# A vision tower of layers and attention tail: two loops and a tail made into one stream with an order for each engine

## The chip, the cores and the metric

The kernel runs on one core of a Trainium2 chip. The metric is the device time of one execution in microseconds, the median of three runs. Engines are called PE (TensorE), DVE (VectorE), ACT (ScalarE), POOL (GpSimd) and SP (SyncE, which here only issues transfers).

## The reference

Four images of 32 x 128 x 128 become 4 x 256 tokens of width 128. Two transformer layers with linear attention follow, then an attention block of width 192 (12 heads of 16) and a routed transformer block of the same width. Reduced to what is computed:

```python
x = einsum('bchpwq,dcpq->bhwd', patches, conv_w) + conv_b        # 4 x 256 x 128
for i in range(2):
    q, k, v = split(_ln(x, ln1_g[i], ln1_b[i]) @ qkv_w[i])       # 8 heads of 64
    q = softmax(q, axis=-1) * scale                              # over the head's 64
    k = softmax(k, axis=-2)                                      # over the tokens
    ctx = einsum('bhnd,bhne->bhde', k, v)
    x = x + einsum('bhnd,bhde->bhne', q, ctx) @ out_w[i] + out_b[i]
    x = x + gelu(_ln(x, ...) @ ff1_w[i] + ff1_b[i]) @ ff2_w[i] + ff2_b[i]
h = _ln(x, ...) @ head_w + head_b                                # 4 x 256 x 192
# a1: attention whose softmax runs over the queries (axis=2)
h = h + (softmax(q1 @ k1.T * scale, axis=2) @ v1) @ Wo + bo
# a2, on z = layernorm(h)
e = gelu(_ln(z, r_ln_g, r_ln_b) @ r_in_w.T + r_in_b); ...        # r1 to r4: two bits a token
m = z + bits[..., 0:1] * ((softmax(q2 @ k2.T * scale) @ v2) @ wo.T + bo)
out = m + bits[..., 1:2] * (gelu(_ln(m, ...) @ fc1_w.T + fc1_b) @ fc2_w.T + fc2_b)
out = out + one_hot(indices, 3) * (out @ lra_down.T @ lra_up)    # down, sel, up
return h + out
```

## The kernel before

Tokens lie in tiles of 128 rows, two to a batch (`TPB`), and everything is done batch by batch for `B` = 4 batches. Most names are parts of the work (`k`, `kT`, `ctx`, `at.s`, `fc1`), and each engine has a program with a branch for each part. For every part PE counts `full[part]` when its result is in PSUM, and the reader counts `done[part]` when the room is free again.

There are three sections. `PRE` (line 67) is the patch product in two halves of 16 chunks and the embedding. `BODY` is one layer, and all engines run it in a hardware loop `Fori(0, L)` (lines 382, 483, 660, 952) with the same semaphores counted on. Within a layer the stages kT, ctx, qT, ctxw and att each go over all four batches before the next. The tail is `ORDER_TEXT` (line 86), one list of parts that PE, DVE, ACT and POOL all walk in the same order, each taking what is its own. It has eight attention instances, `INSTANCES`: a1 and a2 for four batches.

PSUM is four slots of 1024 columns (two banks each), given round robin in the order of the parts. `take()` (line 272) waits until the part four places earlier is done. SBUF holds images and conv weights in `big` and `mid`, which are then used again for layers and tail. The layer weights have room for one layer: SP loads the second layer's over the first's (lines 333 to 347), then fc1 and fc2 over those (L353, L354).

The scores of an attention need q and k in fp32r, in two parts (high and low), laid out so that a 64-row product gives q_hi k_hi + q_hi k_lo + q_lo k_hi. Before, DVE makes `qk_parts` from at.qk's result in three steps of 768 columns (L740, L744, L746), and PE spreads them with constant selector matrices `selr` (`a1.rep`, `a2.rep`, three units an instance, L1116). DVE (L760) or ACT (L596) copies each unit to `qk_wide`. For a2 the scores are made twice: `a2.m` (keys along the columns) for the maxima, six units an instance, and `at.s`. The maxima are set into `negmax`, transposed by 12 transposes a batch (`a2.mT`, L1128) and added to the queries by DVE (L844). A unit of `at.s` or `a2.m` is four products of 256 columns (L1071). DVE reduces each 128 x 1024 unit to its maxima (L768), and ACT takes the exponential (L560 for a1 with its sums, L567 for a2). `at.pv` multiplies with the values in one 768-column slot and DVE copies it out in one piece (L782).

ACT's tables: `load_table` (L481) is a one-column activation in front of a stage, and other loads are put where the function changes.

## Time and profile before

| | us |
|---|---|
| median of 3 runs | 404.69 (403.65 to 404.92) |
| span of the profiled execution | 402.6 |
| median less that span | 2.1 |
| PE busy | 350.5 (87%) |
| DVE busy | 269.7 (67%) |
| ACT busy | 207.8 (52%) |
| POOL busy | 91.9 (23%) |

The profiled execution's span runs from its first to its last instruction. What is around it is taken from the median of the timed runs. The strips show the course of the whole: 40 slices of 10 us, each digit the busy share in tenths, PEclk the granted clock of TensorE in tenths of 2.4 GHz.

```profile
PE   5996799989799998977577778989899989999996
...
DVE  0025679793587975589997898998887778522412
ACT  0015279625467655622865575478552855861231
...
PEclk9999699998899998999788899999999999999999
DMA  8999200010400000030000000000000000000001
```

The images and most of the weights are loaded in the first 40 us. The two layers run from 41.6 to 172 us, the tail from there. Two things recur below: the busy sum of an engine in a stretch, and the price of one instruction, read as the mean of its group or from the starts in the timeline. A fp32 product stands in the records twice.

### The profile page before, as it was taken

The numbers are of one execution on the slowest core, as the hardware profiler recorded it, in microseconds if no ns is written. First come the engines' busy times: TensorE is split into PE (matmuls) and PEld (weight loads), VectorE is DVE, ScalarE is ACT, GpSimd is POOL, SyncE is SP. The second block draws the span as 40 slices with busy tenths as digits, with TensorE's granted clock in tenths as the row PEclk, the third lists the DMA queues.
The fourth block names the chain that finished last, engine by engine and source line by source line (L and its number), as shares of the span: only waits on it lengthen the run. The fifth ranks groups of instructions, "written<-read, shape, count | busy, mean of one in ns | idle before, by whom it ended". The sixth has DMA issues, their size and how long they took to land.

```text
span 402.6 us, 7203 instructions
## 1 busy us (share of the span) xinstructions
PE 350.5 (87%) x2704; PEld 283.0 (70%) x2704; DVE 269.7 (67%) x590; ACT 207.8 (52%) x481; POOL 91.9 (23%) x149
## 2 busy tenths in 40 slices
PE   5996799989799998977577778989899989999996
PEld 2442777879677897956455565867578766879996
DVE  0025679793587975589997898998887778522412
ACT  0015279625467655622865575478552855861231
POOL 0004334645421924660010220010010000001100
PEclk9999699998899998999788899999999999999999
DMA  8999200010400000030000000000000000000001
GB/s 306 406 414 297 80 2 2 2 34 1 135 2 0 0 0 0 0 120 0 2 1 2 0 2 2 1 2 2 0 2 0 2 2 2 0 2 2 0 20 60
DMA packets 7578, 19.15 MB, mean 48 GB/s; under 512 B 1248, under 2 KB 4064, under 8 KB 7040
## 3 DMA queue, kind: packets, MB, share of 16 engines
q1 hardware_dynamic: 5392, 16.41, 11.7%
q10 hardware_dynamic: 2160, 2.38, 1.7%
q8 instruction: 18, 0.29, 0.3%
q14 instruction: 8, 0.07, 0.0%
HBM read 18.00 MB, written 0.79 MB: 47 GB/s over the span
## 4 chain that ended last, share of the span: by engine, by line
PE 56%; DVE 26%; ACT 10%; issue 5%; POOL 2%; DMA 1%; POOLq 0%; DVEq 0%
PE psum L942 10%; PE psum L913 7%; ACT big L560 6%; DVE smax L768 6%; PE psum L1204 5%; PE psum L1144 5%; PE psum L1059 4%; PE psum L1212 4%; PE psum L1024 4%; DVE qk_wide L760 2%; DVE qsum L680 2%; PE psum L1050 2%; PE psum L1071 2%; DVE stats L619 2%; PE psum L1042 2%
## 5 line engine op out<-in xcount | busy, mean ns | idle before, releaser
L942 PE MATMUL psum<-qk_wide 128*128 128x256 f32 (+1 forms) x288 | 54.6, 350 | 11.3 <-POOL qk_wide L385 6.8
L768 DVE TENSOR_REDUCE smax<-psum 128x4 f32<-128x1024 f32 x48 | 56.6, 1214 | 5.1 <-PE psum L1071 4.8
L942 PEld LDWEIGHTS psum<-qk_wide 128*128 128x128 f32 x288 | 46.8, 216 | 17.3 <-issue 10.6
L560 ACT ACTIVATE big<-psum,smax 128x256 f32<-128x256 f32 x96 | 44.0, 487 | 23.1 <-DVE smax L768 23.1
L370 POOL TENSOR_TENSOR vareps<-moments,epsilon 128x2 f32<-128x2 f32 x20 | 5.4, 272 | 157.6 <-DVE moments L624 157.5
L1071 PE MATMUL psum<-qk_wide 64*128 64x256 f32 x288 | 29.9, 312 | 7.7 <-ACT big L560 3.4
L913 PE MATMUL psum<-big,mid 128*128 128x512 f32 x64 | 29.8, 627 | 4.9 <-DMA big<-im 4.9
L1071 PEld LDWEIGHTS psum<-qk_wide 64*128 64x128 f32 x288 | 21.6, 188 | 16.9 <-issue 13.5
L1144 PE MATMUL psum<-big,mid 128*32 128x256 f32 x384 | 25.8, 423 | 3.3 <-DVE mid L777 1.5
L567 ACT ACTIVATE big<-psum 128x1024 f32<-128x1024 f32 x24 | 23.2, 1026 | 9.1 <-PE psum L1071 9.1
L913 PEld LDWEIGHTS psum<-big,mid 128*128 128x128 f32 x64 | 12.8, 203 | 20.4 <-issue 15.5
L507 ACT ACTIVATE big<-psum,nkmax 128x256 f32<-128x256 f32 x32 | 14.8, 473 | 19.6 <-DVE nkmax L668 19.6
L643 DVE COPY xs<-psum 128x256 f32<-128x256 f32 x4 | 1.7, 414 | 32.7 <-PE psum L922 32.7
L1204 PE MATMUL psum<-big,lw 96*128 96x256 f32 x96 | 22.3, 384 | 0.7 <-issue 0.3
L1144 PEld LDWEIGHTS psum<-big,mid 128*32 128x32 f32 x384 | 13.5, 120 | 13.3 <-issue 5.0
L1116 PE MATMUL psum<-qk_parts,selr 64*128 64x256 f32 x192 | 16.9, 302 | 5.3 <-ACT big L560 2.5
L560 ACT ACTIVATION_READ_ACCUMULATOR big<-psum,smax 128x1 f32 x96 | 21.0, 219 | 0.0
L1204 PEld LDWEIGHTS psum<-big,lw 96*128 96x128 f32 x96 | 17.7, 190 | 3.6 <-issue 0.7
L609 ACT ACTIVATE mid<-psum,colp 128x256 f32<-128x256 f32 x24 | 9.6, 473 | 20.0 <-PE psum L1204 20.0
L1116 PEld LDWEIGHTS psum<-qk_parts,selr 64*128 64x128 f32 x192 | 13.7, 191 | 8.2 <-ACT big L560 3.5
L395 POOL TENSOR_TENSOR big<-big,qrec 128x1024 f32<-128x1024 f32 x8 | 15.2, 1904 | 18.3 <-DVE qrec L685 17.7
L536 ACT ACTIVATE big<-psum,lc 128x256 f32<-128x256 f32 x32 | 12.6, 475 | 12.1 <-PE psum L942 12.1
(165 smaller groups left out, 764.3 us busy)
## 6 DMA issues: line engine op xcount, KB each, us to landing
big<-im SPq DMA_DIRECT2D x8, 512.0 KB, 8.1
big<-im SPq DMA_DIRECT2D x4, 1024.0 KB, 18.6
lw<-wl SPq DMA_DIRECT2D x3, 768.0 KB, 5.8
lw<-wl SPq DMA_DIRECT2D x6, 256.0 KB, 13.4
lw<-w_fc SPq DMA_DIRECT2D x2, 576.0 KB, 5.1
mid<-cw ACTq DMA_DIRECT2D x8, 128.0 KB, 8.5
a_w<-w_a SPq DMA_DIRECT2D x2, 432.0 KB, 19.5
out<-os SPq DMA_DIRECT2D x4, 192.0 KB, 1.9
```

Source lines behind the costliest of these rows:

```text
L560: last = nc.scalar.activation(probs[:, p % 2, u, r, x, :], s[:, r, x, :], ACT.Exp, bias=smax[:, p, u // G, h:h + 1], accum_out=ssum[:, b, ...
L567: nc.scalar.activation(probs[:, b % 2, u, :, :, :], slot("at.s", k).rearrange("p (r x n) -> p r x n", r=2, x=2), ACT.Exp).then_inc(done["a ...
L768: nc.vector.tensor_reduce(smax[:, q, u // G, 4 * (u % G):4 * (u % G) + 4].rearrange("p (x r) -> p r x", x=2), slot(part, k).rearrange("p ( ...
L913: last = mm(slot("conv", h)[:, 0:512], conv_w[:, k, :], image[:, h, k, :], start=(k == 0), stop=(k == KC - 1))
L942: last = mm(out_, stationary(x), moving(y), start=(n == 0), stop=(n == 2))
L1024: last = mm(s[:, D * t:D * (t + 1)], hidT[:, b, m, P * t:P * (t + 1)], w_ff2[:, m, :], start=(m == 0), stop=(m == PAIRS - 1))
L1059: last = mm(s[:, 512 * t:512 * t + E], x[:, c, P * t:P * (t + 1)], w[:, c, :], start=(c == 0), stop=(c == 1))
L1071: last = mm(s[:, at:at + N], qk_wide[rows_, z, stationary + 2 * g + x, P * t:P * (t + 1)], qk_wide[rows_, z, moving + 2 * g + x, :], start ...
L1116: last = mm(s[:, N * x:N * (x + 1)], selr[at, x % 2, kind + o, :], qk_parts[at, o, u, :], start=(o == 0), stop=(o == 1))
L1144: last = mm(s[32 * j:32 * j + 32, N * g:N * (g + 1)], av[:, TPB * b + t, 4 * g + j, :], probs[:, p % 2, G * t + g, j % 2, j // 2, :], star ...
L1204: last = mm(s[:, N * m:N * (m + 1)], fc1w[:, c, P * (3 * u + m):P * (3 * u + m + 1)], xT[:, b, c, :], start=(c == 0), stop=(c == 1))
L1212: last = mm(s[:, 512 * t:512 * t + E], hid2T[:, m, P * t:P * (t + 1)], fc2w[:, m, :], start=(m == 0), stop=(m == HM - 1))
```

## The change

The layers and the tail become one stream, and each engine gets an order of its own: `PE_TEXT`, `ACT_TEXT`, `DVE_TEXT`, `POOL_TEXT`, `SP_TEXT`. The hardware loops are gone: layer parts carry an index 0 to 7 for (layer, batch). Parts of layer 1 of one batch stand beside layer 0 of another and beside the tail of a third, and the first layer's parts stand between the patch products. PSUM is eight banks, and each part's bank is written in `PE_TEXT` (`q:0@0`); 29 kinds take one bank and the others two. `at.pv` and `scale` are three units each. SBUF is laid out anew so that the weights of both layers are resident, with double or triple buffers for layer tiles. In front of its scores a q or k part isn't multiplied with selectors: SP copies its rows into `qk_wide` with twelve transfers from SBUF to SBUF, 32 rows each (one more for a2 where zeros must be put back). ACT writes the high part of at.qk directly, with bias, and DVE makes the low part in one operation a group. The scale is folded into the weights by POOL. The maxima are one 24-row tile, made by two transposes and one copy, and a transfer puts it into `qk_wide`. The core of the diff (the orders after their first lines, the new SBUF layout, renamed indices and waits on reused room left out):

```diff
-ORDER_TEXT = """
-lnfT:0 head:0 lnfT:1 head:1 an:0 lnfT:2 head:2 lnfT:3 a1.xT:0 an:1 an:2 at.qk:0 at.v:0 a1.xT:1 a1.rep:0:0
...
+PE_TEXT = """
+conv:0:0@7 conv:0:1 conv:0:2 conv:0:3 conv:1:0@4 embed:0@5 conv:1:1 embed:1@3 ln1T:0@7 conv:1:2 q:0@0 ln1T:1@3 k:0@6
+conv:1:3 v:0@0 embed:2@5 v:1@2 embed:3@7 kT:0@4 k:1@0 ctx:0@6 q:1@2 qT:0@4 kT:1@6 ln1T:2@1 ln1T:3@0 ctxw:0@5 ctx:1@4
...
+a1.xT:1@0 kT:7@6 ff1:6@2 v:7@6 at.qk:1@4 at.v:0@1 at.s:0:0@2 at.s:0:1@6 at.v:1@0 ff2:6@1 at.s:0:2@4 qT:7@2 at.s:0:3@6
+ctx:7@0 at.pv:0:0@1 at.s:0:4@2 at.s:0:5@4 lnfT:2@1 at.s:1:0@6 ctxw:7@1 head:2@0 at.pv:0:1@2 att:7@1 at.pv:0:2@3
...
+at.s:3:2@2 at.s:3:3@6 at.s:3:4@4 at.qk:5@0 at.s:3:5@6 a2.r1:1@4 at.v:4@2 at.s:4:0@0 a2.rg:0@3 a2.zT:2@5 at.v:5@2
+at.s:4:1@6 at.pv:3:0@4 at.pv:3:1@2 at.s:4:2@4 at.qk:6@0 a2.m:1:0@2 a2.r2:0@6 at.s:4:3@4 a2.r1:2@7 at.pv:3:2@2
...
+at.pv:6:1@3 a2.m:3:1@4 at.pv:6:2@6 a2.m:3:2@0 a2.m:3:3@2 a2.rg:3@7 fc1:0:0@4 a2.m:3:4@2 a2.m:3:5@6 fc1:0:1@0 a2.r2:3@6
+a2.cT:1@4 a2.mT:3@7 a2.r3:2@2 fc2:0@0 at.s:7:0@2 a2.cT:2@6 a2.nT:1@5 outT:0@0 at.s:7:1@2 a2.r4:2@4 at.s:7:2@6
...
+ACT_TEXT = """
+wq:0 conv:0 ln1T:0 ln1T:1 wf:0 q:0 conv:1 k:0 v:0 kT:0 v:1 k:1 qT:0 kT:1 ln1T:2 q:1 wf:1 ln1T:3 wq:1 v:2 q:2 k:2
+ln2T:0 qT:1 kT:2 k:3 ff1:0 qT:2 q:3 kT:3 ln2T:1 ln1T:4 v:3 ff1:1 ln2T:2 k:4 ff1:2 q:4 ln1T:5 qT:3 kT:4 v:4 k:5 q:5
...
+SP_TEXT = """
+at.qk:0 at.qk:1 at.qk:2 at.qk:3 fc:0 a2.mT:0 at.qk:4 at.qk:5 at.qk:6 a2.mT:1 a2.mT:2 at.qk:7 a2.mT:3 up:0 up:1 up:2
+up:3
...
-        psum = ctx.enter_context(nc.psum_tensor("psum", [P, NSLOT * 1024], f32))
+        psum = ctx.enter_context(nc.psum_tensor("psum", [P, NBANK * 512], f32))
...
+            for who, count in OCCUPANTS[name, k]:
+                pe.wait_ge(done[who], count)
...
+            sp.dma_start(w_qkv[0], wl[0, :, 0:1536]).then_inc(qkv_in[0], 16)
             for k in range(NSECOND):
...
+            sp.wait_ge(full["conv"], 2)
+            sp.dma_start(w_qkv[1], wl[1, :, 0:1536]).then_inc(qkv_in[1], 16)
+            sp.dma_start(w_ff1[1], wl[1, :, 2048:2560]).then_inc(wl_in[1], 16)
...
+                elif part == "at.qk":
+
+                    z = i % 2
+                    if i < 2:
+                        sp.wait_ge(wide_set[z], 2)
+                    sp.wait_ge(done["at.qk"], i + 1)
+                    if i >= 2:
+                        sp.wait_ge(full["at.s"], 6 * (i - 1))
+                        if INSTANCES[i - 2][0] == "a2":
+                            sp.wait_ge(negmax_zeroed, 1)
+                            sp.dma_start(qk_wide[z][MAXSLOT::32, 0:AP2, :].bitcast(f32), zeros).then_inc(wide_in[z], 16)
+                    for kind, base in (("q", 0), ("k", AP2)):
+                        for o, slots in enumerate((SLOTS_HI[kind], SLOTS_LO[kind])):
+                            for s in slots:
+                                for j in range(2):
+                                    rows_ = slice(64 * (kind == "k") + 32 * j, 64 * (kind == "k") + 32 * j + 32)
+                                    sp.dma_start(qk_wide[z][s::SLOTS, base + G * j:base + G * (j + 1), :].bitcast(f32),
+                                                 qk_parts[rows_, o, :, :].bitcast(f32)).then_inc(wide_in[z], 16)
+                elif part == "a2.mT":
+                    sp.wait_ge(done["a2.mT"], i + 1)
+                    sp.dma_start(qk_wide[AT["a2", i] % 2][MAXSLOT::32, 0:AP2, :].bitcast(f32),
+                                 max_rows).then_inc(max_in, 16)
...
-            act.dma_start(sel_f32, selectors).then_inc(sel_in, 16)
...
+            load_table(ACT.Exp)
+            act.wait_ge(params_in, 96)
+            for part, i, u in ACT_ORDER:
...
+                elif part == "at.qk":
+                    a, _ = INSTANCES[i]
+                    act.wait_ge(full["at.qk"], i + 1)
+                    if i == 0:
+                        act.wait_ge(scaled, 1)
+                        act.wait_ge(full["ff1"], FIRST_OVER)
+                    else:
+                        act.wait_ge(wide_in[(i - 1) % 2], WIDE[i - 1])
+                    for g in range(G):
+                        last = nc.scalar.activation(qk_parts[:, 0, g, :], slot("at.qk", i)[:, N * g:N * (g + 1)],
+                                                    ACT.Identity, bias=col("qkb" + a[1], g))
+                    last.then_inc(hi_set, 1)
...
-                    nc.vector.tensor_copy(qk_parts[:, 0, :, :], qkf).then_inc(hi_set, 1)
...
+                    dve.wait_ge(hi_set, i + 1)
+                    for g in range(G):
+                        last = nc.vector.scalar_tensor_tensor(
+                            out=qk_parts[:, 1, g, :], in0=slot("at.qk", i)[:, N * g:N * (g + 1)],
+                            scalar=col("qkb" + a[1], g), in1=qk_parts[:, 0, g, :].bitcast(f32), op0=ALU.add,
+                            op1=ALU.subtract)
+                    last.then_inc(done["at.qk"], 1)
...
-                elif part == "a1.rep":
...
+                    nc.vector.tensor_copy(max_rows.bitcast(f32r), slot("a2.mT", b)[0:24, 0:N]
+                                          ).then_inc(done["a2.mT"], 1)
...
-                elif part in ("a1.rep", "a2.rep"):
...
+                    for t in range(TPB):
+                        last = tr(s[0:NM, P * t:P * (t + 1)], negmax[:, t, :], ident[:, :])
```

## Rows read from the trace of the kernel before

**Rows 1.** The page, busy time, share and instructions of each engine, whole span.
```profile
PE 350.5 (87%) x2704; PEld 283.0 (70%) x2704; DVE 269.7 (67%) x590; ACT 207.8 (52%) x481; POOL 91.9 (23%) x149
```

**Rows 2.** The page, chain that ended last, by engine.
```profile
PE 56%; DVE 26%; ACT 10%; issue 5%; POOL 2%; DMA 1%; POOLq 0%; DVEq 0%
```

**Rows 3.** Table by stage: busy us (count), clock, DMA share, GB/s.
```profile
107.00:172.00 65.00, 58.84 (x515) 54.10 (x516) 47.22 (x110) 38.16 (x80) 28.45 (x39) 0.95 0.06 15
...
180.00:300.00 120.00, 99.28 (x844) 75.57 (x843) 106.83 (x194) 72.98 (x231) 13.09 (x28) 0.94 0.00 1
...
340.00:399.70 59.70, 59.10 (x401) 51.53 (x392) 21.77 (x69) 25.23 (x45) 7.05 (x17) 1.00 0.02 7
```

**Rows 4.** Timeline of ACT, start: start us, us, engine, line, operation.
```profile
26.65 0.69 ACT L472 ACTIVATE mid<-psum,colp 128x512 f32<-128x512 f32 x1 [4.47 <-DMA colp<-cols]
```

**Rows 5.** Timeline of PE, pieces at full clock: start us, us, line, operation, records.
```profile
118.55 10.00 PE L942 MATMUL psum<-qk_wide 128*128 128x256 f32 x54 [0.60 <-ACT big L507]
...
145.36 7.31 PE L1010 MATMUL psum<-mid,big 128*128 128x128 f32 x64
...
241.84 1.79 PE L1116 MATMUL psum<-qk_parts,selr 64*128 64x256 f32 x24
...
245.89 1.32 PE L1071 MATMUL psum<-qk_wide 64*128 64x256 f32 x16 [0.39 <-ACT qk_wide L596]
...
357.60 2.80 PE L1144 MATMUL psum<-big,mid 128*32 128x256 f32 x48
...
374.23 4.07 PE L1212 MATMUL psum<-lw,mid 128*128 128x192 f32 x24
...
379.93 5.42 PE L1204 MATMUL psum<-big,lw 96*128 96x256 f32 x24
...
385.18 1.46 PE L1059 MATMUL psum<-upw,big 96*128 96x192 f32 x8
...
386.48 0.60 PE L1042 MATMUL psum<-identity,nrm 128*96 128x128 f32 x4
```

**Rows 6.** Groups of DVE: shapes, count, busy us, mean ns, idle before.
```profile
L760 DVE CAST qk_wide<-psum 128x1024 fp32r<-128x1024 f32 x12 | 14.1, 1211 | 1.0 <-PE psum L1116 1.0
...
L844 DVE TENSOR_TENSOR qk_wide<-psum,qk_wide 128x1024 fp32r<-128x1024 f32 (+1 forms) x8 | 7.3, 952 | 2.9 <-PE psum L1128 2.9
...
L740 DVE TENSOR_TENSOR xs<-psum,colp 128x768 f32<-128x768 f32 x8 | 7.6, 952 | 2.8 <-PE psum L1050 2.6
...
L744 DVE CAST qk_parts<-xs 128x768 fp32r<-128x768 f32 x8 | 4.5, 560 | 0.3
...
L746 DVE TENSOR_TENSOR qk_parts<-xs,qk_parts 128x768 fp32r<-128x768 f32 x8 | 7.7, 959 | 0.3
...
L709 DVE TENSOR_TENSOR xs<-psum,xs 128x256 f32<-128x256 f32 x16 | 6.7, 417 | 9.8 <-POOL xs L421 5.6 <-PE psum L1024 4.2
...
L782 DVE COPY mid<-psum 128x768 f32<-128x768 f32 x8 | 7.6, 955 | 7.2 <-PE psum L1144 7.1
```

**Rows 7.** Groups of ACT, as above.
```profile
L596 ACT ACTIVATE qk_wide<-psum,colp 128x512 fp32r<-128x512 f32 (+1 forms) x8 | 6.9, 905 | 0.0
...
L596 ACT ACTIVATE qk_wide<-psum 128x1024 fp32r<-128x1024 f32 (+1 forms) x8 | 6.3, 808 | 3.0 <-PE psum L1116 3.0
...
L502 ACT ACTIVATE qk_wide<-psum,lc 128x256 fp32r<-128x256 f32 x8 | 4.6, 570 | 0.0
...
L481 ACT ACT_TABLE_LOAD x5 | 6.4, 1283 | 0.1
```

**Rows 8.** Timeline of SP's issues, then the DMA view: KB each, us to landing.
```profile
11.87 6.83 SPq L324 DMA_DIRECT2D a_w<-w_a  x1
...
170.75 0.42 SPq L354 DMA_DIRECT2D lw<-w_fc  x1
...
lr<-lrows ACTq DMA_DIRECT2D x2, 64.0 KB, 24.8
...
out<-os SPq DMA_DIRECT2D x4, 192.0 KB, 1.9
```

More of the change, by code:

```diff
@@ L29 @@
 L, NH, DH, M = 2, 8, 64, 512
+J = L * B
 INNER = NH * DH
@@ new lines @@
+FIRST_OVER = max(OF[0, b] for b in range(B)) + 1
+YDVE = [sum(b in DVE_NORMS for l, b in LAYERS[:j + 1]) for j in range(J)]
+IN_LAYERS = ("n1", "ln1T", "ab", "k", "q", "v", "kT", "qsum", "qn", "ctx", "ctxw", "qT", "att", "n2", "ln2T", "fb", "ff1", "ff2")
+UNITS = {"conv": 4, "at.s": 6, "a2.m": 6, "at.pv": 3, "scale": 3, "fc1": 2}
+PE_TEXT = """
+conv:0:0@7 conv:0:1 conv:0:2 conv:0:3 conv:1:0@4 embed:0@5 conv:1:1 embed:1@3 ln1T:0@7 conv:1:2 q:0@0 ln1T:1@3 k:0@6
+conv:1:3 v:0@0 embed:2@5 v:1@2 embed:3@7 kT:0@4 k:1@0 ctx:0@6 q:1@2 qT:0@4 kT:1@6 ln1T:2@1 ln1T:3@0 ctxw:0@5 ctx:1@4
@@ new lines @@
+att:0@3 q:2@0 v:2@6 k:2@4 ctxw:1@6 k:3@0 ln2T:0@7 qT:1@2 kT:2@4 q:3@6 att:1@2 ff1:0@4 ctx:2@3 qT:2@0 ff2:0@5 ln2T:1@1
+ctxw:2@3 kT:3@6 att:2@3 ln1T:4@6 v:3@4 ff1:1@0 k:4@4 ln2T:2@3 q:4@6 ctx:3@3 ff2:1@2 ff1:2@0 v:4@4 ctxw:3@3 ln1T:5@7
+ff2:2@6 qT:3@2 kT:4@0 k:5@6 q:5@0 ctx:4@4 att:3@2 ln1T:6@3 qT:4@6 kT:5@0 v:5@4 ctxw:4@7 k:6@2 ctx:5@7 att:4@6 q:6@4
+ln2T:3@2 qT:5@6 ctxw:5@0 v:6@2 ff1:3@6 ln2T:4@2 att:5@1 kT:6@2 ff1:4@4 ff2:3@1 ln2T:5@7 ff2:4@5 ctx:6@6 ff1:5@0
+ln1T:7@2 ctxw:6@6 lnfT:0@5 ff2:5@1 head:0@3 qT:6@4 k:7@6 att:6@2 lnfT:1@0 a1.xT:0@1 head:1@0 at.qk:0@2 ln2T:6@1 q:7@4
@@ new lines @@
+"""
+DVE_TEXT = """
+wq:0 embed:0 n1:0 embed:1 n1:1 q:0 k:0 qsum:0 embed:2 embed:3 n1:2 wf:0 k:1 n1:3 ctx:0 q:1 ln1T:2 ctxw:0 ln1T:3 ctx:1
+qsum:1 att:0 q:2 k:2 n2:0 ctxw:1 wq:1 k:3 qsum:2 q:3 att:1 ctx:2 n2:1 ff2:0 ctxw:2 n1:4 att:2 qsum:3 n2:2 ln2T:2 k:4
+wf:1 q:4 ff2:1 ctx:3 n1:5 ctxw:3 ff2:2 qsum:4 n1:6 k:5 q:5 ctx:4 ln1T:6 att:3 qsum:5 ctxw:4 k:6 n2:3 ctx:5 att:4
+ln2T:3 q:6 ctxw:5 n2:4 qsum:6 att:5 n2:5 ff2:3 ff2:4 n1:7 ctx:6 nf:0 ln1T:7 ctxw:6 ff2:5 head:0 nf:1 an:0 k:7 att:6
+head:1 n2:6 ln2T:6 an:1 at.qk:0 q:7 qsum:7 at.v:0 at.s:0:0 at.qk:1 at.s:0:1 at.v:1 ff2:6 at.s:0:2 scale:0:0 at.s:0:3
@@ new lines @@
+a2.cT:2 a2.r4:2 a2.o:1 a2.o:2 at.pv:7:0 hn:1 at.pv:7:1 at.pv:7:2 hn:2 a2.r4:3 down:0 a2.cT:3 a2.o:3 hn:3 fc2:1 fc2:2
+fc2:3 down:1 up:0 down:2 down:3 up:1 up:2 up:3
+"""
+POOL_TEXT = """
+embed:0 ab:0 embed:1 ln1T:0 zero:0 ln1T:1 embed:2 ab:1 embed:3 qn:0 ln1T:2 att:0 ln1T:3 qn:1 ab:2 ab:3 fb:0 ln2T:0
+qn:2 att:1 wide:0 fb:1 ff2:0 ln2T:1 ln1T:4 att:2 wide:1 fb:2 ln2T:2 qn:3 scaled:0 ff2:1 ln1T:5 ff2:2 qn:4 ln1T:6 att:3
+qn:5 fb:3 ab:4 ln2T:3 att:4 ab:5 ln2T:4 att:5 av:0 fb:4 ln2T:5 ff2:3 ff2:4 ab:6 fb:5 qn:6 ln1T:7 ff2:5 head:0 att:6
@@ new lines @@
+SPLITS = [("wq", 0), ("wf", 0), ("wq", 1), ("wf", 1)]
+ONE_BANK = ("conv", "embed", "ln1T", "ln2T", "lnfT", "ctx", "ctxw", "att", "ff2", "head", "a1.xT", "at.v", "at.pv", "a1.o",
+            "a2.zT", "a2.r1", "a2.rg", "a2.r2", "a2.r3", "a2.r4", "a2.mT", "a2.nT", "a2.o", "hT", "fc2", "outT", "down",
+            "selT", "up")
+BANK, OCCUPANTS = {}, {}
+_held = [None] * NBANK
+for _e in PE_TEXT.split():
+    _part, _i, _u = entries(_e)[0]
+    _key = (_part, _i if _part == "conv" else unit(_part, _i, _u))
+    if _key not in BANK:
+        _at, _size = int(_e.split("@")[1]), 1 if _part in ONE_BANK else 2
+        BANK[_key] = (_at, _size)
+        OCCUPANTS[_key] = sorted({_held[j] for j in range(_at, _at + _size) if _held[j]})
+        _held[_at:_at + _size] = [(_part, _key[1] + 1)] * _size
@@ L539, in copy_halves @@
[L539 to L547 removed]
+            act.wait_ge(half_set, 1)
+            load_table(ACT.Exp)
```

1401 lines of the change are left out of this document (719 added, 682 removed).

## The prediction

> **What bounds the kernel now.** I read the page's busy shares first, then the chain that ended last, then a table by stage, and only then the prices of single instructions. The page gives PE 87% of the span and DVE 67% [rows 1], but PE's share is made of overlapping, modelled ends, so it isn't a distance to a limit. The chain shows the real thing: 56% PE, 26% DVE, 10% ACT [rows 2]. The work changes hands all the time. The stages tell why [rows 3]. In the second layer (107 to 172 us; the first, from 41.6, is like it) no engine is full for long: PE 58.8 of 65, DVE 47.2, ACT 38.2. From 180 to 300 DVE is busy 106.8 of 120 us, 89%, and it sets the pace. From 340 on PE is busy 99% and DVE only 21.8 of 59.7. So the kernel has a stage that DVE bounds and a stage that PE bounds, with a layer stage in front whose idle time neither can use, because the orders of layers and tail are separate. At the start ACT waits 4.5 us for `colp` and runs its first real instruction at 26.65 [rows 4].
>
> **What dense PE work costs.** In the timeline, the start of one piece to the start of the next is its price. fc1: 24 records in 5.25 (379.93 to 385.18); a 2x2 token product (up, down, o) 1.3; four transposes 0.44; fc2 4.0; pv 2.8; four score units 1.3; three selector units 1.8 [rows 5]. The q, k and v products: 54 records in 10.0, so 24 for one batch in 4.4. ctx/out products: 64 in 7.3, 16 in 1.8 [rows 5]. A batch of a layer is then q, k, v 4.4, ff1 1.5, att 1.8, ff2 1.8, ctxw and ctx 1.9, kT, qT, ln1T, ln2T 2.2: about 13.6, eight of them 109. A batch of the tail comes to about 45.5 by the same prices (fc1 5.25, fc2 4.0, two of each attention part, nine small products and transposes), four of them 182. Patch products and embedding 29. Dense sum before: 320 of 402.6.
>
> **The change on PE.** The selector products go: 24 units at 0.59, 14.1 [rows 5]. The maxima's transposes go from 12 to 2 a batch: 40 at 0.11, 4.4. Dense sum after: 320 - 18.5 = 301.
>
> **On DVE.** Busy now 269.7 [rows 1]. Gone: the copies to `qk_wide` 14.1, the additions of the maxima 7.3, the three 768-wide steps of at.qk 7.6 + 4.5 + 7.7. New: 24 operations of 256 columns from PSUM; the nearest row of that form (L709) gives 0.417, so 10.0; with the 0.57 of ACT's fp32r row as the other end 13.7. The pv copies become 24 of 256 columns: 10.0 in place of 7.6 [rows 6]. The other DVE edits (at.v, cT and down in one instruction where there were two, scale in three where there was one, a 24-row copy) come to nothing within 3 us either way. After: 269.7 - 41.2 + 10.0 + 2.4 = 241.
>
> **On ACT.** Busy now 207.8 [rows 1]. Gone: 6.9 + 6.3 for a2.rep. New: 24 copies to fp32r at 0.57, 13.7, and two constants of 1536 columns, about 1.5 each (an estimate, from the wide form of a2.rep's copy), 3.0. Exp and Gelu now alternate: going through ACT's list I count 26 changes between the functions of the two kinds, where the trace has 13 loads in all (five at L481, the rest at L472, L567, L578, L583 and L609); 13 more at 1.283 are 16.7 [rows 7]. After: 207.8 - 13.2 + 13.7 + 3.0 + 16.7 = 228. It is the third load and not the first. On the table load the Trainium skill ("ScalarE: Activation LUTs", What ACT_TABLE_LOAD costs) counts a drain of about 1.38 us beside the load; the rows show idle time of 0.1 before five loads, so the trace doesn't show that drain; by the page ACT would hold 18 us more, 246, and the forecast would move toward its upper end.
>
> **On the queues.** POOL gains two memsets and the weight scaling and has 23% now, so it hides them. SP gets the new work: for each of eight attention instances 12 transfers of 32 rows x 3 KB (98 KB), 13 where the row of maxima is cleared, and four of the maxima. The trace has no transfer inside SBUF. An issue on SP takes 0.42 in a quiet stretch (L354), a store of 192 KB lands in 1.9 [rows 8]. So an instance takes 13 x 0.42 = 5.5 + 1.9 = 7.4 us. The other end is the loaded start, where issues took up to 6.83 [rows 8]. I take the quiet row, as the stage is quiet. From the third instance on SP also waits until the scores two instances back are done, and the first use follows, in PE's list, behind 8.5 us (instance 5), 6.5 (6) and 7 (7) of other PE work by the prices above. So 7.4 is covered or misses by a microsecond. If it isn't covered, the transfers of the maxima queue behind it on SP and at.s of a2 waits on them. The Trainium skill ("SBUF — State Buffer", The DMA setup-cost knee) speaks against the splitting: one transfer over 128 partitions instead of many small ones, each with about 2 us fixed. That 2 us agrees with the 1.9 of the store; by its rule without overlap an instance would take 12 x 2.4 = 29 us. No transfer here has this form, and that is my slow rival's direction.
>
> **At the start** SP puts the q, k, v weights (0.79 MB) in front of the second image half, and ACT's queue loses the 512 KB of selectors, but ACT now waits for six parameter loads before anything. `colp` behind the selectors let ACT start at 26.65; `lr`, last but one then, landed 24.8 after its issue at about 7, near 32 [rows 4, 8]. The six now stand where ident and selectors stood. I take DVE's first work at 26; bounds 24 and 32. Weights of layer 1 are resident and their 1.7 MB move no wait that I can see.
>
> **The sum** has four terms. (a) DVE starts: 26. (b) The stretch that DVE bounds, to the last maximum of a2 (`a2.m:3:5`). DVE's list behind that point holds about 24 us, near the 21.8 of the last stage now [rows 3]; so 241 - 24 = 217 stand in front. At the 89% that the densest stage reaches now: 244. PE has 301 - 62 - 19 = 220 in that stretch (90%), ACT about 195 (80%); all fit, none with room. The first 15 us can't be filled, as only two batches have begun and the second image half lands near 32: 4 us. (c) What PE's list holds behind that point: 7 fc1 units 18.4, 4 fc2 16, 11 token products 14.3, 14 transposed tiles 6.2, pv 2.8, rest 5: 62.7, at 99% [rows 3] 63. (d) last addition, issue, landing 0.6 + 0.4 + 1.9 = 2.9. Together 26 + 244 + 4 + 63 + 2.9 = 340 of span, against 402.6. The median of the runs is 404.69, 2.1 more than that span: **342 us**. Where does the gain come from? 18.5 of dense PE work and 29 of DVE are gone, and the other 44 us of the gain is idle time, of the layers above all, that tail work fills.
>
> The bounds of (b) carry the range: at 95%, 228, 326 in all; at 83% (three engines nearly full, in fixed orders, is harder than now with ACT at 61%), 261, 359; with the late start 365.
>
> **Rivals.** (1) Full overlap: DVE has slack because its work is spread well, and only PE counts: 4.9 + 301/0.99 + 2.9 + 2.1 = 314. For it: eight banks and an order for each engine; against it: DVE's 217 in 219 us of room, which no stage now shows. (2) The spread lands late: at 0.7 us a transfer and 3.8 to the last landing an instance takes 13 us, 6 over its cover; six gated instances give 34: 376. For it: the maxima queue behind the same SP; against it: the quiet issue row. (3) Slower than before: the same place, transfers inside SBUF that run one after another. It needs 63 us over six gated instances, 10.5 each over the 7.3 of cover, so 1.2 us for each of 13. At 1.5 us an instance takes 21.5: 342 + 85 = 427. The loaded issues of rows 8 are for it, the quiet ones against it. (4) The lists don't do what they say: an early wait on one engine holds the others (the six loads, or `at.qk` behind the layer's last ff1) so that layers and tail don't mix. Then the tail begins at 172 as now and saves only the 18.5 of PE and some 10 of DVE's 29 where DVE sets the pace: about 376.
>
> **Chances.** Forecast (326 to 365) 0.66; full overlap 0.10; late spread or lists that hold each other (365 to 400) 0.18; slower 0.04; no change 0.02. A measurement of this kernel tells about 0.3% from no change. Faster by more than that 0.94, within it 0.02, slower 0.04. The range that leaves out 2 in 10: 318 to 376.
>
> **What would show it.** Right: DVE's sum near 241 and PE's records fewer by the 192 of the selectors; DVE near 89% until about 275, then PE near 99% for 63 us; 26 table loads or a little more; at.s and a2.m seldom waiting for a DMA. Wrong: PE's waits led by DMA into `qk_wide` (rival 2 or 3); PE at 97% throughout (rival 1); ACT above 240 and in the chain; DVE's first work after 30.

## The result, and the profile after

The changed kernel takes **385.62 us** (median of 4 runs, 384.02 to 387.79) where the kernel before takes 404.17 beside it (4 runs): a ratio of 0.956, interval 0.951 to 0.962. The forecast was 342, its range 318 to 376. The sign was right, but only 18.6 us of the 62 came. The profiled execution is the one of 387.79, its span 385.6; the median of the four is 2.2 below it. In some runs below a few of a kernel's executions took 1 to 5% longer at a lower granted clock; the medians are of the others, and where there were such executions the text names them.

The first fence is the page of the changed kernel: span, busy shares, three of the strips in 40 slices of 9.6 us, the chain by engine, and one of the rows on DMA issues. The lines answer to [rows 1] and [rows 2].

```profile
span 385.6 us, 6936 instructions
## 1 busy us (share of the span) xinstructions
PE 343.6 (89%) x2472; PEld 270.5 (70%) x2472; DVE 242.7 (63%) x584; ACT 222.6 (58%) x499; POOL 92.7 (24%) x159
...
PE   5956999999999999798879899697979889999996
...
DVE  0003778978698578479986988469884574534122
...
PEclk9996999999999999979979789877886999999999
...
PE 52%; DVE 15%; ACT 8%; DMA 8%; SPq 5%; issue 5%; POOL 3%; ACTq 2%; DVEq 0%; POOLq 0%
...
parts<-parts SPq DMA_DIRECT2D x96, 96.0 KB, 2.3
```

DVE's work is what was forecast (242.7, forecast 241), ACT's too (222.6, 228). But DVE is nowhere near its 89%, it is 63% of the span, and the strip of the clock has sevens and a six from slice 18 on, where the kernel before was granted 0.94 from 180 to 300 [rows 3]. In the chain, transfers, SP's queue and "issue" now have 18%.

The table by stage (busy us with counts for PE, PEld, DVE, ACT and POOL, then granted clock, DMA share, GB/s), to be held beside [rows 3]:

```profile
0.00:33.00 33.00, 20.37 (x42) 8.75 (x43) 1.15 (x1) 3.54 (x4) 0.32 (x6) 0.95 0.98 372
42.00:160.00 118.00, 114.25 (x976) 102.65 (x975) 94.30 (x227) 87.04 (x165) 58.78 (x80) 1.00 0.06 18
160.00:335.00 175.00, 152.24 (x1124) 111.95 (x1123) 127.14 (x298) 113.21 (x294) 22.51 (x49) 0.87 0.21 58
335.00:382.70 47.70, 47.70 (x315) 43.10 (x314) 15.19 (x45) 17.79 (x36) 7.18 (x20) 1.00 0.03 9
```

There are four stages (33 to 42, where patch product and layers meet, is left out) and none is DVE's. From 42 to 160 the layers are dense at last: PE 97%, DVE 80%. From 335 on PE is at 100%. Between them, from 160 to 335, no engine is full: PE 87%, DVE 73%, ACT 65%, and PE's 152 busy us contain slow ones, for the clock granted is 0.87. These 175 us are the mixed stretch of attention, layers' ends and selection of a2.

Who is waited for there, from the waits of PE between 160 and 335 (total us, times, longest), and what the two clock levels do (timeline of PE): eight records of L1070 before and after a wait of 3.41 us, and twelve of `at.qk` (the fc1 row of [rows 5] has 24 of that shape in 5.42 us, so 12 in 2.7):

```profile
PE psum L1082 <- DVE parts L877: 4.8, 2, 3.4
PE psum L1082 <- ACT room L693: 4.3, 5, 1.3
PE psum L1082 <- DMA parts<-parts: 3.8, 2, 2.3
PE psum L1082 <- ACT room L698: 3.2, 3, 1.6
PE psum L1053 <- DVE nrm L767: 1.1, 2, 0.9
...
241.95 1.46 PE L1070 MATMUL psum<-a_w,room 96*128 96x192 f32 x8
246.83 0.50 PE L1082 MATMUL psum<-parts 64*128 64x256 f32 x4 [3.41 <-DVE parts L877]
...
247.96 2.58 PE L1070 MATMUL psum<-a_w,room 96*128 96x192 f32 x8
...
289.54 5.49 PE L1061 MATMUL psum<-room,a_w 96*128 96x256 f32 x12
```

No single wait leads. They come to the 22.8 us of the 175 in which PE is idle, none is longer than 3.4, and at.s (L1082) waits in turn for DVE's low parts, ACT's exponentials and the transfers. After such waits the granted clock goes to 0.5, which is 1.2 GHz, and dense pieces take twice their time.

### The profile page after: what moved, and what is told of

It reads as the page before. It is cut to its first block, busy times and chain, and to the rows that moved or that the text cites. A ratio compares the mean times of both kernels' runs of the same rounds, so it can differ in the third digit from the quotient of the medians.

```text
span 385.6 us, 6936 instructions
## 1 busy us (share of the span) xinstructions
PE 343.6 (89%) x2472; PEld 270.5 (70%) x2472; DVE 242.7 (63%) x584; ACT 222.6 (58%) x499; POOL 92.7 (24%) x159
## 2 busy tenths in 40 slices
DMA packets 11784, 27.50 MB, mean 71 GB/s; under 512 B 2744, under 2 KB 5448, under 8 KB 11240
## 4 chain that ended last, share of the span: by engine, by line
PE 52%; DVE 15%; ACT 8%; DMA 8%; SPq 5%; issue 5%; POOL 3%; ACTq 2%; DVEq 0%; POOLq 0%
PE psum L1070 6%; DMA lr<-lrows 6%; PE psum L1319 5%; SPq L435 5%; PE psum L1061 5%; PE psum L1082 5%; PE psum L1257 4%; PE psum L1044 4%; PE psum L1327 4%; PE psum L1097 3%; DVE nrm L767 3%; ACT room L693 3%; DVE smax L898 3%; PE psum L1199 2%; DMA parts<-parts 2%
## 5 line engine op out<-in xcount | busy, mean ns | idle before, releaser
L1082 PE MATMUL psum<-parts 64*128 64x256 f32 x288 | 35.2, 341 | 18.6 <-DVE parts L877 4.8
L1044 PE MATMUL psum<-parts 128*128 128x256 f32 (+1 forms) x288 | 51.7, 329 | 0.2
L1082 PEld LDWEIGHTS psum<-parts 64*128 64x128 f32 x288 | 23.8, 204 | 35.1 <-issue 29.4
L693 ACT ACTIVATE room<-psum,smax 128x256 f32<-128x256 f32 x96 | 44.1, 502 | 2.7 <-DVE smax L898 2.4
L1044 PEld LDWEIGHTS psum<-parts 128*128 128x128 f32 x288 | 41.0, 190 | 4.9 <-issue 1.0
L1097 PE MATMUL psum<-room 128*128 128x512 f32 x64 | 32.5, 664 | 4.9 <-DMA room<-im 4.9
L1257 PE MATMUL psum<-room 128*32 128x256 f32 x384 | 28.7, 440 | 0.3 <-DVE room L909 0.3
L1061 PE MATMUL psum<-room,a_w 96*128 96x256 f32 x96 | 27.4, 444 | 1.1 <-ACT room L663 0.7
L460 POOL TENSOR_TENSOR rstd<-vareps,minushalf 128x2 f32<-128x2 f32 x36 | 25.6, 711 | 2.8
L698 ACT ACTIVATE room<-psum 128x1024 f32<-128x1024 f32 x24 | 23.3, 1025 | 4.7 <-PE psum L1082 4.6
## 6 DMA issues: line engine op xcount, KB each, us to landing
room<-im SPq DMA_DIRECT2D x4, 1024.0 KB, 18.6
```

What stands on the lines that cost most here:

```text
L460: nc.gpsimd.tensor_tensor(rstd[:, tiles(b)], vareps[:, tiles(b)], minushalf[:, :], ALU.pow).then_inc(ln_rstd, 1)
L693: last = nc.scalar.activation(probs[PROBS[k]][:, r, x, :], s[:, r, x, :], ACT.Exp, bias=smax[:, i, u % 2, h:h + 1], accum_out=ssum[:, b, u ...
L698: last = nc.scalar.activation(probs[PROBS[k]], s, ACT.Exp)
L1044: last = mm(out_, stationary(x), moving(y), start=(n == 0), stop=(n == 2))
L1061: last = mm(s[:, N * g:N * (g + 1)], w[:, c, P * g:P * (g + 1)], x[:, c, :], start=(c == 0), stop=(c == 1))
L1082: last = mm(s[:, at:at + N], qk_wide[z][rows_, stationary + 2 * g + x, P * t:P * (t + 1)], qk_wide[z][rows_, moving + 2 * g + x, :], start ...
```

## Experiments

All times below are medians, and ratios are to the kernel before, timed in the same round on the same chip (its median was 403.3 to 403.8 in every round). "Back" is against the 385.6 of the changed kernel.

### 1. Four single causes

**The start.** Each engine waits only for the parameter loads that it uses.

```diff
-                act.dma_start(lc[:, NLCOL * l:NLCOL * (l + 1)], lcols[l]).then_inc(params_in, 16)
+                act.dma_start(lc[:, NLCOL * l:NLCOL * (l + 1)], lcols[l]).then_inc(lc_in, 16)
...
-            act.wait_ge(params_in, 96)
...
+                    if i == 0:
+                        act.wait_ge(params_in, 32)
                     act.wait_ge(full["conv"], i + 1)
```

> The changed kernel, but ACT no longer waits for all six parameter loads before its first work: the patch epilogue waits for identity and column parameters, the layer norm's columns and the bias rows have semaphores of their own. Theory A (the late start costs what it lasts, since PE is busy 98% from 42 to 160 us): ACT's first copy moves from 30.35 to 18 to 20, its patch epilogue from 31.7 to 22 to 24, the first q product from 42.2 to about 34, and the time falls by 6 to 9 us, to about 378. Theory B (the tail's waits take it back): less than 2 us.

Measured: 377.0 us (ratio 0.931, 0.926 to 0.936), 8.6 back: theory A. The cause stands in the timelines of ACT at the start, the changed kernel first, then this one; `lr`, the last of the six loads, is what ACT waited for, and DVE's first work came right behind ACT's, at 31.85:

```profile
30.35 1.47 ACT L572 CAST parts<-room 128x1536 fp32r<-128x1536 f32 x1 [18.27 <-DMA lr<-lrows]
```

```profile
18.75 1.47 ACT L574 CAST parts<-room 128x1536 fp32r<-128x1536 f32 x1 [6.58 <-DMA room<-wl]
```

**The transfers.** One of the twelve of an instance is left, eleven are left out, so the scores are formed from old rows.

```diff
-                                for j in range(2):
+                                for j in range(1 if (kind, o, s) == ("q", 0, 0) else 0):
```

> The changed kernel with one of the twelve transfers of each attention instance; the other eleven are left out, so the scores are wrong and only the time counts. An instance's spread takes 0.6 + 2.3 in place of 7.5 + 2.3 us. Theory A (the spread of the head pairs, at 0.63 us for each issue, is what holds PE between 160 and 335 us and lets its clock fall): the time falls by 25 us or more, to 360 or less, and the granted clock of that stretch rises from 0.87 to over 0.93. Theory B (the eight chains of PE, DVE and ACT steps hold it, the transfers are covered): it falls by less than 8 us.

Measured: 378.3 us (0.937, 0.934 to 0.941), 7.3 back: theory B, just. So the transfers cost something in the changed kernel, but a small part of the 43.6 that are missing.

**Table switches.** Every Gelu becomes Identity, so that ACT loads its tables once; the activation function is left out.

> The changed kernel with Gelu replaced by Identity everywhere, which no table load separates from Exp; the values are wrong, the durations of the activations are the same. 26 loads of 1.28 us, 33 us of ACT, go. Theory A (ACT's order with its table changes holds the tail): the time falls by 12 us or more. Theory B (ACT, busy 58%, has room): less than 5 us.

Measured: 378.3 us (0.937, 0.934 to 0.940), 7.3 back, between the two theories. ACT's 25 loads of 1.283 us are worth 7 us of the 32 us that they last.

**No mixing.** The lists are sorted so that the layers' parts stand ahead of the tail's.

```diff
+PE_TEXT, ACT_TEXT, DVE_TEXT, POOL_TEXT = (layers_first(t) for t in (PE_TEXT, ACT_TEXT, DVE_TEXT, POOL_TEXT))
```

> The changed kernel with each engine's list sorted into two sections, patch product and layers first, then the tail, both in the order they had. Theory A (the mixing of layers and tail is what brings the measured gain of 18 us): the time rises by 12 us or more, to 397 or above. Theory B (the gain comes from the work that was removed and the denser layers alone): it rises by less than 5 us, or falls, since in the mixed stretch PE waits in fixed orders.

Measured: 434.1 us (1.073, 1.068 to 1.078). That is 48.5 above the changed kernel and slower than the kernel before. Theory A: so the mixing works and is worth more than the whole measured gain (the banks and buffers stayed those of the mixed order, so this isn't the best unmixed kernel); my rival 4 (lists that don't mix) isn't what happened.

### 2. Do they add up?

Start, one transfer and one table together, with the same two parts of the computation left out.

> The changed kernel with the earlier start, one of twelve transfers (the others left out) and Identity in place of Gelu: the three edits that alone took 8.6, 7.3 and 7.3 us off. Theory A (three separate costs that add up): the time falls by 20 to 25 us, to about 362. Theory B (one shared wait, in which only the latest of several inputs counts): by 30 us or more, since each alone left the others in place. Theory C (each takes the same slack): by 12 us or less.

Measured: 354.4 us in two executions (353.99 and 354.71), 31.3 back, where the three alone sum to 23.2; two more took 360.65 and 361.74, and the median of all four is 27.9 back. By the first two it is theory B, by all four it stands between A and B; either way the three cost more together than alone. The clock of its profiled execution is 0.985 instead of 0.932. That fewer waits keep PE at full speed, and that this is the part above the sum, fits the clock but isn't shown by itself.

### 3. Is PE the limit, and are the transfers at an edge?

**Every score product twice**, into the same place, 288 more products.

```diff
+                        for again in range(2):
+                            last = mm(s[:, at:at + N], qk_wide[z][rows_, stationary + 2 * g + x, P * t:P * (t + 1)],
+                                      qk_wide[z][rows_, moving + 2 * g + x, :], start=True, stop=True)
```

> The changed kernel with every product of at.s and a2.m done twice into the same place, with the same result: 288 more products, 19 us of dense PE work at full clock, nearly all between 160 and 335 us, where PE's dense work is about 112 of 175 us and its granted clock 0.87. Theory A (PE waits there, and its clock falls because it waits): the clock rises to 0.93 or more and the time changes by less than 5 us. Theory B (PE's own throughput at the granted clock sets that stretch): the time rises by 15 us or more.

Measured: 383.9 us (0.950, 0.944 to 0.957), 1.8 less than the changed kernel with some 19 us more of PE work (an estimate, 288 products at the price of [rows 5]): theory A. The added work costs nothing here, but not because PE had 19 us of idle time to give: its idle time from 160 to 335 fell only from 22.8 to 18.9 us. Most of it was paid for by the clock: from 0.87 to 0.96 over 175 us are some 16 us at full speed, an estimate from the two rows. The row 160 to 335 of the table by stage, the clock third from the end, 0.96 where the changed kernel has 0.87:

```profile
160.00:335.00 175.00, 156.09 (x1429) 122.87 (x1432) 127.50 (x303) 115.96 (x297) 23.89 (x51) 0.96 0.22 59
```

**Twice as many transfers**, each of half the columns, the same bytes.

> The changed kernel with each of the twelve transfers of an instance split in two of half the columns: the same bytes, 96 more issues of about 0.6 us, so that an instance's spread takes 15 + 2.3 us in place of 7.5 + 2.3. Theory A (the transfers are covered, with little room: leaving eleven of twelve out gave only 7.3 us): six instances miss their cover by about 7 us each, the time rises by 25 to 45 us, to above 404, slower than the kernel before. Theory B (much room): it rises by less than 10 us.

Measured: 452.4 us (1.121, 1.111 to 1.131), 66.8 more, and slower than before: the way of theory A, and more than its 25 to 45. SP's timelines, twelve issues of the changed kernel and 24 of this one, then what PE waited for over the whole of this one's span:

```profile
153.32 7.56 SPq L435 DMA_DIRECT2D parts<-parts  x12
```

```profile
154.39 15.70 SPq L437 DMA_DIRECT2D parts<-parts  x24
...
PE psum L1085 <- DMA parts<-parts: 55.4, 7, 10.2
```

With the same bytes the issues take twice as long: 0.63 us each, and 0.65 in halves. (The page's packets went up as well, from 11784 to 28681, with 2.0 us to landing in place of 2.3.) An instance takes 7.56 + 2.3 to the last landing = 9.9 us, against the 7.4 of my sum and its cover of 6.5 to 8.5. Taking eleven away gives 7.3 and adding twelve costs 66.8. They stand right at their edge, where my rival 3 begins. Doubled, it happens.

**The start once more**, with the small loads between the patch weights, and with SP issuing the eight high-part transfers as soon as these are written.

> A version that should beat both, complete and correct by design: the earlier start, with the small parameter loads put among the weights of the patch product (after the fourth of eight), and SP issuing the eight transfers of the high part as soon as ACT has made it, the four of the low part after DVE. Theory: the patch epilogue starts 2 to 4 us before that of the earlier start, and an instance's last transfer lands 1 to 1.5 us sooner: 2 to 6 us less than the earlier start alone, 371 to 375. If the tail takes it back, 377.

Measured: 377.3 us (0.937, 0.930 to 0.943), nothing over the first start (377.0). But two changes cancel in it. ACT's patch epilogue in the timelines, the first start's and then this one's, with a row of what PE waited for in this one:

```profile
22.21 0.69 ACT L566 ACTIVATE room<-psum,colp 128x512 f32<-128x512 f32 x1 [1.98 <-DMA colp<-cols]
```

```profile
29.49 0.69 ACT L569 ACTIVATE room<-psum,colp 128x512 f32<-128x512 f32 x1 [10.25 <-PE psum L1104]
...
PE psum L1104 <- DMA room<-cw: 4.8, 2, 4.2
```

With the small loads among them the patch weights came late: the epilogue began 7.3 us later instead of 2 to 4 earlier, and the first q product at 39.78 instead of 33.06. From that product to the end of the span the kernel took 334.9 us, 8.6 less than the first start's 343.5 (and 9.1 less than the 344.0 of the changed kernel, which starts as late), and PE's waits for the spread's landing fell from 5.5 to 2.2. So the earlier high part is likely worth several us. The run that would show it, with the first start and the high part ahead, wasn't made.

### 4. The clock, the table loads, the order

**Fill the long waits of PE** with transposes, on top of the split start.

```diff
+                if (part, i, u) in FILL:
+                    bank = take(pe, part, unit(part, i, u))
+                    for _ in range(FILL[part, i, u]):
+                        tr(bank[:, 0:P], ident[:, :], ident[:, :])
```

> The waits at the start are split as in the start experiment (377.0 us, granted clock down to 0.76 to 0.91 in seven slices of 20 us between 140 and 300), and ahead of eight steps of PE's list (q of instance 0, ff2 of 2, k of 5, the first scores of three instances and of two selectors, one q/k product) PE turns 3 to 11 transposes of the identity into the PSUM bank that the step then overwrites, 56 in all, at 0.109 us each 6.1 us of extra PE work put into waits that the trace shows to be longer than that. Theory A, the half clock follows the long waits of PE: the clock between 140 and 300 rises above 0.93, and 8 to 15 us come back, so 362 to 369. Theory B, the many short waits on banks set the clock, not these eight: the time stays within 3 us of 377 and the clock under 0.90.

Measured: 375.9 us (0.931, 0.926 to 0.937), 1.1 under the split start: theory B for the time. The clock hardly moved (0.89 from 160 to 335, 0.88 without the fill; 0.950 and 0.941 over the two profiled executions). So the eight fillable waits aren't what mainly lowers it. Where PE waits for a bank there is nothing that it may overwrite.

**Load the tables early.** At some steps the load came behind the semaphore wait of the step that needs it. Two places in the timeline of ACT in the changed kernel:

```profile
268.79 1.28 ACT L728 ACT_TABLE_LOAD   x1
278.22 0.47 ACT L728 ACTIVATE room<-psum,colp 64x256 f32<-64x256 f32 x1 [8.15 <-PE psum L1286]
...
326.29 1.28 ACT L698 ACT_TABLE_LOAD   x1 [3.67 <-PE psum L1082]
327.59 1.02 ACT L698 ACTIVATE room<-psum 128x1024 f32<-128x1024 f32 x1
```

At 326.29 the load waited first, and the exponential began 1.36 us after its release, against 0.02 without a load between. At 268.79 the load ran at once and stood in idle time. Of the 25 switches four are of the first kind, all ahead of exponentials of scores, six of the second, and at fifteen ACT didn't wait at all.

```diff
-ln2T:0 qT:1 kT:2 k:3 ff1:0 qT:2 q:3 kT:3
+ln2T:0 qT:1 kT:2 k:3 gelu:0 ff1:0 qT:2 exp:0 q:3 kT:3
```

> On top of the split start (377.0 us), each of ScalarE's 25 changes between Exp and Gelu is made by a one-column activation put directly ahead of the step that needs it, so that the table load runs before that step's semaphore wait instead of behind it; same loads (26), 25 more small activations of about 0.3 us. In the trace of the changed kernel an activation that had to wait and change tables begins 1.38 us after its release instead of 0.04 us. Theory A, most of these loads stand in ScalarE's idle time once they are moved: 25 x 1.34 = 33 us of latency are moved, of which the run with one table got back 7.3 us in all, so 5 to 8 us come back: 369 to 372. Theory B, ScalarE is busy when these steps come, and the load costs the same before or after the wait: 376 to 379, the extra activations on top.

Measured: 371.5 us (0.920, 0.918 to 0.923), 5.5 under the split start: theory A for the time, without leaving anything out. But the 33 us of latency that the expectation counts as moved aren't there to move: what stood behind waits was four loads, some 5.4 us, near the 5.5 that came back. That these four are the whole of it isn't shown.

**Sort the lists anew.** The same work at other places, found by replaying the lists with durations from the traces; the second time the durations were varied, and PE ran at half clock after long waits.

> The same as the early table loads (22 of them kept), and the five lists sorted anew: some 63 of 308 steps of PE's list, 47 of ScalarE's, 52 of VectorE's and 35 of GpSimd's stand at other places, mostly by fewer than ten, and 126 banks differ; every operation, transfer, buffer and dependence is the same. The new places were found with the durations that the trace of the start experiment shows for each operation (0.63 us for a transfer's issue, 2.3 us to its landing, 1.34 us for a table load, 0.109 us for a transpose). Theory A, the changed kernel's lists are an order for other durations, and PE's 45 us of waits in the start experiment are waits of the order: 350 to 362, with the clock above 0.93 between 160 and 300. Theory B, the waits lie in chains that no order takes away (scores, transfers, selector, 16 rows of each instance behind the one before): within 3 us of the kernel with early table loads.

> A second sorting, again on top of the split start and the early table loads (371.5 us), with the same operations, transfers, buffers and dependences; 63 of 308 steps of PE's list, 45 to 50 of ScalarE's, 58 of VectorE's and 31 of GpSimd's stand elsewhere and 147 banks differ from the list it starts from. The first sorting (375.8) had been fitted to one set of durations with PE always at its full clock, and gave 372.4 us of span at a clock of 0.959 where it was to give 350 to 362; its layers waited 2.7 us at one step where the fitted order left none. [...] Theory A, the order's share is real but small, since an order that stands up to such variation has little left to win: 362 to 368. Theory B, the lists are as good as an order can be, and all of what is left is in chains and clock: 370 to 373. Theory C, an order that has been fitted is spoilt again by what the fit leaves out: 374 or more.

Measured: 372.1 us for the first (369.61 and 374.53; two more executions took 377.12 and 377.17, with them the median is 375.8) and 377.1 for the second (0.933, 0.929 to 0.937; six executions, 374.79 to 378.27). The list that they start from gave 370.47 to 371.98. So the first gained nothing clear (theory B), and the second lost 5.5 us (theory C). The second one's waits of PE between 42 and 160 point to what the replay had left out. Its first row, where the same wait was 1.7 us in the list that it started from:

```profile
PE psum L1048 <- DVE nrm L777: 6.6, 6, 2.3
```

### 5. The missing piece in the layers

PE waits for normalised rows (`nrm`). Their tile, on DVE, in the kernel before and in the changed one (minimum, median, longest ns, first and last start, shape):

```profile
L630 DVE TENSOR_SCALAR nrm<-xs,moments,rstd x40: 314/341/762, 30.3 to 173.0; 128x128 f32<-128x128 f32 x40
```

```profile
L767 DVE TENSOR_SCALAR nrm<-xs,moments,rstd x40: 314/344/1927, 35.8 to 214.5; 128x128 f32<-128x128 f32 x40
```

The median is the same, and the longest has gone from 762 to 1927 ns. The timelines of DVE and POOL at such a place in the changed kernel:

```profile
105.82 2.18 DVE L767 TENSOR_SCALAR nrm<-xs,moments,rstd 128x128 f32<-128x128 f32 x2
...
105.99 1.93 POOL L484 TENSOR_TENSOR room<-room,qrec 128x1024 f32<-128x1024 f32 x1 [0.64 <-DVE qrec L832]
```

Two normalisations that take 0.34 us each are in work for 2.18, until GpSimd's product of 1.93 us is done. Summed over DVE's instructions, what they lasted beyond their own usual length is 3.9 us in the kernel before and 13.5 in the changed one, nearly all of it in 16 normalisations, each beside a GpSimd instruction. The Trainium skill ("SBUF — State Buffer", Who interferes with whom) says that VectorE and GpSimd share a port pair, held for a whole instruction, and that copies and tensor_scalar can take it while tensor_reduce can't; the trace agrees, no reduce and no read from PSUM among the long ones.

**Cut GpSimd's long instructions up** (on top of the early tables), **or shorten the longest** (leaves seven of eight heads of q without their reciprocal).

```diff
-                    nc.gpsimd.memset(qk_wide[i][:, 0:AP2, :].bitcast(f32), 0.0).then_inc(wide_set[i], 1)
+                    for a in range(AP2):
+                        last = nc.gpsimd.memset(qk_wide[i][:, a, :].bitcast(f32), 0.0)
+                    last.then_inc(wide_set[i], 1)
```

> On top of the early table loads (371.5 us): GpSimd's long instructions are cut up and nothing else: the product of q with its reciprocal (1.96 us, 8 of them) into four, the zeroing of the wide buffers (1.38 us, 2) into six, the zeroing of the value buffers (0.74 us, 4) into two. In that run's trace 15 of the 72 normalisations on VectorE (340 to 372 ns alone) took 0.73 to 1.93 us, each beside a GpSimd instruction that had begun before it, and ended some 85 to 150 ns after that one; 12.4 us in all. Theory A, VectorE's normalisation is held until GpSimd's instruction ends, and PE waits for some of these: the slow ones fall under 0.9 us each, their excess from 12.4 to 4 to 7 us, and the time by 2 to 5 us, to 366 to 369. Theory B, the held ones are covered by other waits: the excess falls and the time stays within 1.5 us of 371.5. Theory C, the long instruction isn't what holds it: the excess stays.

> On top of the early table loads (371.5 us): GpSimd multiplies only the first of the eight heads' q by its reciprocal, so this part of the attention's normalisation is left out; the instruction falls from 1.96 to about 0.3 us, eight times, 13 us of GpSimd's work. Of the 15 held normalisations of that run three lie beside this instruction, with 0.8, 1.6 and 0.4 us of excess. Theory A, both the hold and GpSimd's own 1.96 us (which the transposes of q wait for) stand on PE's path in the layers: 4 to 8 us come back, 364 to 368. Theory B, the layers' PE waits are set elsewhere: under 1.5 us.

Measured: 369.5 us (0.914, 0.911 to 0.917; a sixth execution took 374.01, with it 369.8) and 368.9 (0.911, 0.908 to 0.914), 2.0 and 2.6 under the early tables; the normalisations' excess falls from 12.4 to 8.0 and to 9.0. So the hold follows the length of GpSimd's instruction, but only some 2 us of it stand on the path, between theories A and B.

**Sort with the hold counted**, twice from different starts, on top of the cut-up instructions.

> A third sorting, on top of the cut-up GpSimd instructions (369.8 us), with the same operations, transfers, buffers and dependences: 63 of PE's 308 steps, 25 to 32 of ScalarE's, 57 of VectorE's, 34 of GpSimd's and one transfer stand elsewhere, 137 banks differ, and 19 of the 25 early table loads are kept. The two sortings before gave nothing (375.8 and 377.1); both had been fitted with every normalisation at 0.34 to 0.37 us, and in the second one's trace PE waited for normalised rows six times, up to 2.3 us, where a normalisation lay beside a GpSimd instruction. This one is fitted with that hold (a normalisation ends some 90 ns after the GpSimd instruction that began before it), with the durations of the cut-up run, and with PE's half clock after long waits. Theory A, the order was worth something all along and the hold spoilt the fit: 358 to 364. Theory B, a fitted order gains nothing on the chip, since the durations vary from run to run by more than the order wins: 368 to 376.

> The same sorting made a second time from another start, on top of the cut-up GpSimd instructions (369.8 us): 53 of PE's steps, 28 to 35 of ScalarE's, 59 of VectorE's, 34 of GpSimd's stand elsewhere, 141 banks differ, all 25 early table loads kept. It tells whether what the first one gives is the fit's or one list's luck. Theory A: 360 to 366, within 3 us of the other. Theory B: 368 to 376.

Measured: 366.2 us (0.906, 0.903 to 0.910) and 365.0 (0.903, 0.899 to 0.907), 3.3 and 4.5 under their base. Two of the second one's six executions took 381.30 and 381.39, at a clock of 0.927 instead of 0.981; none of the first one's six did, and why isn't known. Two sortings agree within 1.2 us, and each of them gains, where of the two without the hold one gained nothing clear and one lost 5.5. That counting the hold is what did it is argued: these two were also fitted to the durations of another kernel, the cut-up one. The order is worth some 4 us: the first lies between its theories (364 and 368), the second within its theory A. The second has the lowest median of this study, and it leaves nothing out: 38.7 us under the kernel before and 20.6 under the changed one. Its page, the span, the busy shares and the strips of PE and of the clock:

```profile
span 362.9 us, 7001 instructions
## 1 busy us (share of the span) xinstructions
PE 331.1 (91%) x2472; PEld 262.0 (72%) x2472; DVE 237.3 (65%) x584; ACT 225.2 (62%) x524; POOL 96.6 (27%) x197
...
PE   4999999999999999888798799986999899999996
...
PEclk9999999999999999999989959999999999999999
```

PE's busy time is 12.5 us less than the changed kernel's for the same 2472 records; the clock of the whole execution is 0.981 where it was 0.932. The excess of DVE's instructions is 4.9.

## Why the prediction was wrong

By its own terms, against the profiled execution of the changed kernel:

- **(a) DVE's first work at 26: 31.85.** The upper bound was 32. I had seen that `lr` landed near 32 and that ACT now waits for it, and still put the start between. 5.9 us over; the split start gave 8.6 back.
- **(b) The stretch to the last maximum, 244 + 4: this is the step that failed.** The maximum `a2.m:3:5` ends here, in the timeline of DVE (two reductions, the second of them this one):

```profile
316.82 2.36 DVE L898 TENSOR_REDUCE smax<-psum 128x4 f32<-128x1024 f32 x2 [0.87 <-PE psum L1082]
```

  The table's row for the whole stretch (busy us of PE, PEld, DVE, ACT and POOL, then clock, DMA share, GB/s):

```profile
31.85:319.20 287.35, 260.98 (x2012) 206.09 (x2013) 219.88 (x516) 192.73 (x447) 83.43 (x131) 0.91 0.19 51
```

  DVE's work there is 219.9 us (the forecast: 217), spread over 287.3. That is 77% where I took 89%, and below my lowest case of 83%. I took the duty of DVE's densest stage [rows 3] and laid it over a stretch in which DVE isn't the bound: in the layers PE is (97%, DVE 80%), and in the mixed part no engine is above PE's 87%. 39.3 us over, nearly the whole miss; some 3 of them are the work, the rest the duty. PE, to which the sum gave 220 us of dense work there, was busy 261, 91%, more than any other engine. By an estimate from this row the clock of 0.91 accounts for 26 of the 41 between, (1 - 0.91) x 287; the sum had no term for it, though PE's busy time before, 350.5, was already 30 above my dense sum of 320.
- **(c) and (d), what stands behind that maximum: 63 + 2.9.** From 319.2 to the end of the span at 385.6 are 66.4. Right, PE at 100%.
- **Sums of work.** DVE 242.7 for 241, ACT 222.6 for 228, 26 table loads for 26, 192 PE records of selectors gone: right. One price was off, the issue of a transfer, 0.63 us instead of the 0.42 of [rows 8], so an instance takes 9.9 instead of 7.4.

**What fills the 39 us of (b)?** The runs give: waits of the spread 7.3, table switches 7.3 (5.5 by early loads), the hold by GpSimd about 2, the order about 4. That is some 19 to 21. They interact: start, transfers and tables together gave 8.1 more than their sum in the faster pair, with the clock at 0.985. The rest, some 10 to 12 us, I ascribe to PE's half clock after its waits: between 160 and 335 the clock is 0.87, so for a quarter of that stretch PE was at half speed, and half of that time, about 23 us, is what its work at full speed would not have taken. Part of these 23 lies in waits anyway, and part is in the gains above already, as fewer waits went with a higher clock there too. This last part is argued from the rows. The one run aimed at the clock alone (filled waits) raised it from 0.88 to 0.89 and shows nothing either way.

**Rivals.** Rival 2 had a right place (a late spread), at some 7 us and not 34. Rival 4's number (376) was near the truth for another reason: the lists do mix, and without mixing the kernel takes 434, not 376. Rival 3 is the neighbour of this kernel: twelve issues more an instance and it is slower than before. What I listed as "wrong" showed itself in part: DVE's first work after 30. PE's waits are not led by the transfers.

## What to carry to other kernels

A forecast for a stream that mixes stages needs a bound for each stretch by itself: the densest duty that one engine shows in one stage isn't one that it keeps where another engine sets the pace. Where three engines each have 65 to 90% of the work and fixed orders, count every hand-over at its real price (issue x count + landing, a table load where it stands behind the wait), and expect them to cost more together than alone. Look at the longest of a group as well as at its mean or median, and ask what ran beside it; and load a table, or anything else that needs no data, ahead of the wait and not behind it.
